# Reordering TensorE's stream in a recommendation tower, and fetching one table's last 128 rows with SyncE

**Trace summary.** One profiled execution on the slowest core, in us unless ns is written; L12 is line 12 of the kernel. 1 busy time (PEld: TensorE's weight loads), 2 busy tenths in 40 slices (PEclk: granted clock), 3 DMA queues, 4 the chain that ended last, 5 costly groups with the idle time before them and its releaser, 6 DMA issues. The chain is left out here.

```text
span 221.5 us, 4930 instructions
## 1 busy us (share of the span) xinstructions
PE 190.8 (86%) x2082; PEld 142.4 (64%) x2082; DVE 145.5 (66%) x158; ACT 54.4 (25%) x154; POOL 154.5 (70%) x164
## 2 busy tenths in 40 slices
PE   0087989959849997999799799999999989999996
PEld 0043558845415873785487387988787969679784
DVE  3499999969995099279539909391918373654640
ACT  3200180241301310312142031413131322232324
POOL 4777777777777777777777777777777777777100
PEclk9999999999995999999999999999999999999999
DMA  6759999999896999899699888999815940000000
GB/s 163 196 189 359 378 270 278 277 187 368 270 223 125 251 359 269 177 295 333 137 206 405 179 132 350 199 214 346 178 19 173 325 92 10 10 7 9 3 3 0
DMA packets 36477, 44.12 MB, mean 199 GB/s; under 512 B 26684, under 2 KB 30024, under 8 KB 33224
## 3 DMA queue, kind: packets, MB, share of 16 engines
q1 hardware_dynamic: 30800, 41.36, 64.3%
q0 software_dynamic: 5120, 1.32, 5.9%
q10 hardware_dynamic: 536, 1.13, 1.6%
HBM read 38.52 MB, written 5.28 MB: 198 GB/s over the span
## 5 line engine op out<-in xcount | busy, mean ns | idle before, releaser
L337 POOL DMA_INDIRECT e_nat<-in_tbl_dram,ids x160 | 154.3, 964 | 51.1 <-issue 48.5
L516 DVE TENSOR_TENSOR prod<-x_odd,bank 128x1024 f32<-128x1024 f32 (+2 forms) x31 | 45.4, 1526 | 32.7 <-issue 28.3
L516 DVE TENSOR_TENSOR prod<-x_even,bank 128x1024 f32<-128x1024 f32 (+1 forms) x30 | 45.3, 1572 | 25.4 <-issue 25.0
L624 PE MATMUL bank<-prod,c_all 128*32 128x128 f32 (+1 forms) x960 | 48.3, 317 | 11.8 <-DVE prod L516 11.1
L546 PE MATMUL bank<-late,small_parts 125*64 125x512 bf16 x216 | 34.8, 393 | 16.2 <-DVE late L492 13.4
L624 PEld LDWEIGHTS bank<-prod,c_all 128*32 128x32 f32 x960 | 26.8, 109 | 27.6 <-DVE prod L516 17.5
L492 DVE TENSOR_SCALAR late<-x_odd,const 125x2048 bf16<-125x2048 f16 x54 | 36.4, 744 | 3.5 <-PE bank L546 2.0
L546 PEld LDWEIGHTS bank<-late,small_parts 125*64 125x64 bf16 x216 | 19.0, 112 | 27.7 <-issue 16.6
L653 PE MATMUL bank<-z,late 128*128 128x128 f32 (+1 forms) x192 | 34.4, 324 | 0.0
L653 PEld LDWEIGHTS bank<-z,late 128*128 128x128 f32 x192 | 28.0, 197 | 4.0 <-ACT z L402 1.2
L670 PE MATMUL bank<-h,late 128*128 128x128 f32 (+1 forms) x192 | 30.6, 312 | 0.0
(11 more groups left out here) (40 smaller groups left out, 104.5 us busy)
## 6 DMA issues: line engine op xcount, KB each, us to landing
x_even<-x_by_f SPq DMA_DIRECT2D x12, 1024.0 KB, 10.8
x_odd<-x_by_f SPq DMA_DIRECT2D x12, 1024.0 KB, 7.6
x_by_f<-x_t SPq DMA_DIRECT2D x32, 160.0 KB
x_nat<-in_r_x_dram SPq DMA_DIRECT2D x8, 624.0 KB, 5.7
e_nat<-in_tbl_dram,ids POOLq DMA_INDIRECT x160, 2.4
x_odd<-idx SPq DMA_DIRECT2D x4, 512.0 KB, 7.1
prod<-in_sel_a_dram SPq DMA_DIRECT2D x1, 1280.0 KB, 11.3
x_odd<-idx ACTq DMA_DIRECT2D x2, 512.0 KB, 4.5
```

What stands on the lines that cost most here:

```text
L337: nc.gpsimd.indirect_dma_start(e_nat[:, g, n * D:(n + 1) * D], None, T[f"tbl_{t}"], bass.IndirectOffsetOnAxis(ap=ids[:, g, t:t + 1], axis= ...
L516: nc.vector.tensor_tensor(into[:, h:h + rows], x[:, h:h + rows], e, ALU.mult).then_inc(prod_ready, 1)
L624: ins = nc.tensor.matmul(zp[32 * q:32 * q + 32, half * W:half * W + wd], c_all[:, k, pair, :], piece[n % NPR][:, pair * wd:(pair + 1) * wd ...
```

**Timings so far.**

| | before |
|---|---|
| time, median of 3 runs | 224.73 us (224.49 to 225.62) |
| time of the profiled execution | 223.32 us |
| its span in the profile | 221.5 us |
| TensorE matmul (PE) busy | 190.8 us, 86% |
| VectorE (DVE) busy | 145.5 us, 66% |
| ScalarE (ACT) busy | 54.4 us, 25% |
| GpSimd (POOL) busy | 154.5 us, 70% |

**Computes.**

```python
e = stack([tbl_t[ids[:, t]] for t in range(16)], axis=1)          # 2048 x 16 x 16
A = repeat(x0, 16, axis=1)                                         # 2048 x 624 x 16
Bm = repeat(e, 39, axis=2).reshape(2048, 624, 16)
z = einsum('bnh,bnd,nk,khd,kd->bkh', A, Bm, alpha, w, hv[..., 0])  # 2048 x 16 x 16
h = concatenate([z.reshape(2048, 256), dense_ctx], axis=1)
h = maximum(h @ W_top1 + b_top1, 0)                                # 272 -> 512
h = maximum(h @ W_top2 + b_top2, 0)                                # 512 -> 256
y = h @ W_top3                                                     # 256 -> 1
```

**Patch.** TensorE's stream gets another order, and the order in which ScalarE empties PSUM and the assignment of scratch banks follow it. Unit 1's transposes and its first two spreads stand between the contractions of unit 0. In each unit but unit 10 the dense layer stands ahead of the last contraction, and in units 1 to 9 the third layer of the unit before stands behind it. The last unit has an order of its own, with both halves of the first layer and the second layer ahead of its second transposes. The last of the one-hot pairs no longer waits for all four of the copies that free its banks before it starts. GpSimd's gather of table 2 for the last 128 samples is dropped; SyncE reads these 128 ids one by one into a register and starts a transfer of one row for each, in nine places between its loads.

```diff
+FETCHED, FETCHES = (STEPS * SUB - 1, 2), [7, 6, 11, 14, 15, 15, 13, 20, 27]
+assert sum(FETCHES) == P and len(FETCHES) == 3 + STEPS - 2
...
 def uses_of(u):
     if u > LAST:
 
         return [("b0", u - 1), ("b1", u - 1), ("y", u - 1)]
-    layers = [("b", u - 1), ("y", u - 1)] if u > 0 else []
-    e = [("e0", u), ("e1", u), ("e2", u)] if u in BY_CHUNK else [("eT", u)]
-    return e + layers + [("a0", u), ("a1", u)]
+    if u == LAST:
+        return [("e0", u), ("b", u - 1), ("e1", u), ("a0", u), ("a1", u), ("e2", u), ("y", u - 1)]
+    if u in BY_CHUNK:
+        return [("e0", u), ("e1", u), ("e2", u), ("b", u - 1), ("y", u - 1), ("a0", u), ("a1", u)]
+    if u == 0:
+        return [("eT", 0), ("eT", 1), ("a0", 0), ("a1", 0)]
+    return ([("eT", u)] if u > 1 else []) + [("b", u - 1), ("a0", u), ("a1", u), ("y", u - 1)]
 
 
 USES = [use for u in range(LAST + 2) for use in uses_of(u)]
+
+BANK_OF = {use: n % NSC for n, use in enumerate(USES)}
+BANK_OF[("b0", LAST)], BANK_OF[("b1", LAST)] = BANK_OF[("e2", LAST)], BANK_OF[("y", LAST - 1)]
+BANK_OF[("y", LAST)] = BANK_OF[("a0", LAST)]
...
     a0, a1, b, y = [(name, u - 1) for name in ("a0", "a1", "b", "y")]
-    if u <= LAST and u not in BY_CHUNK:
-        return [a0, ("eT", u), a1, b, y]
-    if u <= LAST:
-        return [("e0", u), a0, ("e1", u), a1, ("e2", u), b, y]
+    before = [("y", u - 2)] if 2 <= u <= BY_CHUNK[0] else []
+    if u == LAST:
+        return [("e0", u), a0, a1, ("e1", u), b, ("e2", u), y]
+    if u in BY_CHUNK:
+        return before + [("e0", u), a0, ("e1", u), a1, ("e2", u), b, y]
+    if u < LAST:
+        return before + [a0] + ([("eT", u)] if u > 1 else []) + [a1, b]
     return [a0, a1, ("b0", u - 1), ("b1", u - 1), y]
...
+        KEPT_FIRST = (1, 2)
...
+            def fetch(place):
+                g, t = FETCHED
+                n, first = GATHERED.index(t), sum(FETCHES[:place])
+                for p in range(first, first + FETCHES[place]):
+                    row = nc.values_load(ids[p:p + 1, g, t:t + 1], engines=(mybir.EngineType.SP,), min_val=0, max_val=VOCAB[t] - 1,
+                                         skip_runtime_bounds_check_because="the DMA checks its own bounds")
+                    sp.dma_start(e_nat[p:p + 1, g, n * D:(n + 1) * D], T[f"tbl_{t}"][bass.ds(row, 1), :]).then_inc(fetched, 16)
+
             sp.dma_start(ids[:, 0:SUB], ids_rows[:, 0:SUB]).then_inc(ids_in[0], 16)
             sp.dma_start(small[:], T["alpha_and_tables"]).then_inc(small_in, 16)
             sp.dma_start(const[:], T["const"]).then_inc(const_in, 16)
             sp.dma_start(ids[:, SUB:], ids_rows[:, SUB:]).then_inc(ids_in[1], 16)
             sp.dma_start(vectors[:], T["vectors"]).then_inc(vectors_in, 16)
+            sp.wait_ge(ids_in[1], 16)
+            fetch(0)
...
                 load_x(c, 1)
+            fetch(1)
...
             load_x(2, 1)
+            fetch(2)
             for s in (2, 3):
...
                     load_x(c, s)
+                fetch(s + 1)
                 if s + 2 < STEPS:
...
-                        gather(SUB * s + at // P, t, gathered_chunk[u][c])
+                        if (SUB * s + at // P, t) != FETCHED:
+                            gather(SUB * s + at // P, t, gathered_chunk[u][c])
...
-            for g in range(4):
+            for g in KEPT_FIRST + (0, 3):
                 keep(1, g)
             for name, of in emptied_in(0):
                 empty(name, of)
             for g in range(4):
                 keep(2, g)
+            empty("eT", 1)
...
-                if pair > 0 and c == 0:
+                if 0 < pair < NPAIR - 1 and c == 0:
...
-                for g in range(4):
+                for g in (0, 3, 1, 2):
+                    if pair == NPAIR - 1 and c == 0 and g in KEPT_FIRST:
+
+                        pe.wait_ge(oh_kept, 4 * (pair - 1) + KEPT_FIRST.index(g) + 1)
...
+                if u == 1:
+
+                    pe.wait_ge(oh_kept, 4 * (NPAIR - 1) + 1)
...
+                group = SUB * s + at // P
                 for landed in range(c + 1):
-                    pe.wait_ge(gathered_chunk[u][landed], 16 * len(LAST_GATHERS[landed]))
+                    pe.wait_ge(gathered_chunk[u][landed], 16 * sum((group, t) != FETCHED for t in LAST_GATHERS[landed]))
+                    if (group, FETCHED[1]) == FETCHED and FETCHED[1] in LAST_GATHERS[landed]:
+                        pe.wait_ge(fetched, 16 * P)
...
-            def unit(u):
-                first_layer(0, u - 1)
-                transpose_e(u)
-                first_layer(1, u - 1)
-                spread_e(u, 0)
-                spread_e(u, 1)
-                second_layer(u - 1)
-                spread_e(u, 2)
-                contract(0, u)
-                third_layer(u - 1)
-                for k in range(1, NPIECE):
-                    contract(k, u)
-                dense_layer(u)
-
 
             contract(0, 0)
             spread_e(0, 1)
             spread_e(0, 2)
-            for k in range(1, NPIECE):
-                contract(k, 0)
+            transpose_e(1)
+            contract(1, 0)
+            spread_e(1, 0)
+            contract(2, 0)
+            spread_e(1, 1)
+            contract(3, 0)
             dense_layer(0)
+            contract(4, 0)
+
+            def unit(u):
+                first_layer(0, u - 1)
+                if u > 1:
+                    transpose_e(u)
+                first_layer(1, u - 1)
+                if u > 1:
+                    spread_e(u, 0)
+                    spread_e(u, 1)
+                second_layer(u - 1)
+                spread_e(u, 2)
+                for k in range(4):
+                    contract(k, u)
+                dense_layer(u)
+                contract(4, u)
+                third_layer(u - 1)
+
             for u in range(1, BY_CHUNK[0]):
                 unit(u)
-            for u in BY_CHUNK:
-                transpose_chunk(0, u)
-                first_layer(0, u - 1)
-                spread_e(u, 0)
-                first_layer(1, u - 1)
-                transpose_chunk(1, u)
-                contract(0, u)
-                spread_e(u, 1)
-                transpose_chunk(2, u)
-                contract(1, u)
-                spread_e(u, 2)
-                second_layer(u - 1)
-                contract(2, u)
-                contract(3, u)
-                third_layer(u - 1)
-                contract(4, u)
-                dense_layer(u)
+
+
+            u = LAST - 1
+            transpose_chunk(0, u)
+            first_layer(0, u - 1)
+            spread_e(u, 0)
+            first_layer(1, u - 1)
+            transpose_chunk(1, u)
+            contract(0, u)
+            spread_e(u, 1)
+            transpose_chunk(2, u)
+            contract(1, u)
+            spread_e(u, 2)
+            second_layer(u - 1)
+            contract(2, u)
+            contract(3, u)
+            third_layer(u - 1)
+            contract(4, u)
+            dense_layer(u)
+
+            u = LAST
+            transpose_chunk(0, u)
+            first_layer(0, u - 1)
+            first_layer(1, u - 1)
+            spread_e(u, 0)
+            second_layer(u - 1)
+            transpose_chunk(1, u)
+            contract(0, u)
+            spread_e(u, 1)
+            dense_layer(u)
+            contract(1, u)
+            transpose_chunk(2, u)
+            contract(2, u)
+            spread_e(u, 2)
+            contract(3, u)
+            third_layer(u - 1)
+            contract(4, u)
             first_layer(0, LAST)
             first_layer(1, LAST)
             second_layer(LAST)
```

More of the change, by code:

```diff
@@ L230, in interaction_tower @@
         gathered_chunk = {u: [sem(f"gathered{u}_{c}") for c in range(3)] for u in BY_CHUNK}
+        fetched = sem("fetched")
         dense_in = sem("dense_in")
@@ L247, in scratch @@
         def scratch(name, s):
-            n = USES.index((name, s))
-            return n % NSC, n // NSC
+            k = BANK_OF[name, s]
+            return k, sum(BANK_OF[use] == k for use in USES[:USES.index((name, s))])
         idx_dram = nc.dram_tensor("idx16", [NDENSE, B], F16, kind="Internal").ap()
```

**Outcome.** Change in run time: +6.2%.

The changed kernel takes 237.88 us (median of 6 runs, 236.42 to 240.48), beside 225.0 us for the kernel before in the same comparison: a ratio of 1.062, 95% interval 1.057 to 1.067. It is slower by about 13 us. The profiled execution took 237.89 us, with a span of 236.1 us (221.5 us before).

The account below looks back on a forecast made before the run. GpSimd's 160 unbroken gathers and TensorE, 86% busy, were taken to pace the kernel. Most of the early gain was expected lost to gathers, leaving about 1.0 us: 224.7 - 1.0 = 223.7 us, range 221.0 to 225.7.

Parts of the forecast that it names:

- should fit between its loads, unpriced here: SyncE's queue: the row fetches were expected to fit between its loads; no time was put on them.
- The rival: Loads of x, triggered 3 us sooner, delay unit 8's gathers, or SyncE's 128 fetches delay those loads: about 226.5 us; slower 0.20.
- The early gain: Border of units 0 and 1: unit 1's transposes and spreads inside unit 0's waits, that unit ending some 5 us earlier.
- the limit at unit 9: Unit 9's needed gather starts at 179.9 us, lands at 182.3; transposes stood at 183.94, leaving at most 1.6 us of lead.
- its products would start about 1 us later: Last unit: second layer ahead of the second transposes, so products start about 1 us later behind the unit's start.
- The forecast of 1.0 us: Whole kernel: about 1.0 us left as gain after the gathers' limit and the last unit's new order.
- 1.6 us of lead: From unit 9 on, at most 1.6 us; the last unit then starts near 202.5 instead of 204.1 us.
- the dense layer that leaves the tail: Tail of the last unit: the dense layer leaves it, set beside the later products; no size of its own.
- The gather that was taken out: GpSimd: dropping this gather shortens a chain that no longer ends last; no gain was given for it.

**Why the prediction was wrong.**

The forecast was 223.7 us, a little faster; the kernel took 237.9 us. The main cause is that SyncE needs about 0.95 us for each row that it fetches by an id (0.97 us in the last place), 122 us for 128 rows, and can't finish in time: its last row was issued at 215.05 us, TensorE had come to the last unit at 207.10 us and stood still for 8.92 us. With the fetch alone in the kernel before, the time was 238.5 us; with the new order alone it was 224.8 us, the kernel before being at 224.6. The order alone is not what cost the time.

**The step that failed.** The prediction said that SyncE's row fetches "should fit between its loads, unpriced here", and so put them at nothing. The free time could have been read from the timeline of SyncE's queue in the kernel before, here from the loads of step 2 to those of step 7:

```profile
76.50 2.76 SPq L277 DMA_DIRECT2D x_even<-x_by_f  x3
89.75 3.21 SPq L272 DMA_DIRECT2D x_by_f<-x_t  x4
...
93.92 2.27 SPq L277 DMA_DIRECT2D x_odd<-x_by_f  x3
108.50 2.81 SPq L272 DMA_DIRECT2D x_by_f<-x_t  x4
...
112.36 2.34 SPq L277 DMA_DIRECT2D x_even<-x_by_f  x3
127.26 2.71 SPq L272 DMA_DIRECT2D x_by_f<-x_t  x4
130.08 2.49 SPq L277 DMA_DIRECT2D x_odd<-x_by_f  x3
140.47 5.92 SPq L272 DMA_DIRECT2D x_by_f<-x_t  x4
146.57 3.88 SPq L277 DMA_DIRECT2D x_even<-x_by_f  x3
167.62 3.88 SPq L277 DMA_DIRECT2D x_odd<-x_by_f  x3
```

From the end of SyncE's loads of one step of x to its next transfer there were 10.5, 12.3, 12.6, 7.9 and 17.2 us. Into these the change puts 14, 15, 15, 13 and 20 rows, which took 13.4, 14.1, 14.6, 12.2 and 19.6 us. Each place overran by some 2 to 4 us, and the delay is carried on, because one queue issues everything in order: the loads of x were 6.3 us late at step 2 and 18.5 us late at step 7. Behind the last load there had been 32.5 us up to the last unit (171.5 to 204.0 us), enough for 27 rows; begun at 188.9 us they were not in time.

**Why a row is dear.** With row numbers fixed in the program, a row took 0.32 us and the kernel 229.6 us. So the read of the id into a register, which SyncE has to end before it can issue the transfer, is 0.65 us of the 0.97 us; the read instruction itself shows a median of 0.51 us. The Trainium skill, page "DMA: Bandwidth & Descriptors", section "Latency and other measured facts", puts the floor of a `tensor_load` at about 600 ns. The instruction itself goes below that in this trace, with 0.47 us at the least and 0.51 us in the median; what it adds to a row, 0.65 us, is near it.

**How 13 us came together.** In the two traced executions (237.89 us, and 223.39 us with the order alone) the changed kernel's span is 14.5 us longer: it came to the last unit 3.8 us later (207.10 against 203.30), waited 8.9 us, and went through the last unit up to the third layer in 17.5 instead of 15.7 us, since the granted clock was 0.50 behind the wait and 16 first-layer matmuls took 3.62 us there. With the last 27 rows in one transfer the kernel took 227.7 us, so about 10 of the 13 us hang on that last place.

Of the 3.8 us, 3.0 us arose in unit 3. TensorE came to that unit at 105.35 us and waited 6.1 us for its gathers. That used up an early start and no more, as the transposes stood at 111.48 us, with the order alone at 111.37. But the granted clock fell to 0.67 in the wait and to 0.50 behind it: eight first-layer matmuls took 2.82 instead of 1.89 us. It fell to 0.50 once more at the unit's end (129 to 131 us), as it had one unit earlier with the order alone (107 to 109 us), and unit 4's transposes stood at 133.02 instead of 129.91 us. The late loads of x are not shown to be the cause of this wait: the last landing of unit 3's gathers is at 111.44 us in the trace, in the kernel before it was at 110.65 us. TensorE came 5.5 us sooner than before to gathers that landed 0.8 us later.

**The rival was named, but missed the largest part.** The prediction's strongest other side was that the fetches hold up the loads of x, at 226.5 us. They did hold them up, by 6.3 to 18.5 us. What was left of the loss with the last 27 rows in one transfer, 2.9 us over the order alone, is near what this rival had; how much of it comes through the loads is not shown. The prediction missed that the last unit also waits for the fetch itself.

**The early gain was there and was lost to the gathers, as forecast, but sooner.** Unit 1 was to end some 5 us sooner; in the changed kernel unit 2's transposes stood at 86.26 us, 5.8 us sooner than before. With the order alone it was only 0.9 us, as unit 1's transposes now waited 4.9 us for their gathers. The prediction looked for the limit at unit 9, by a landing 2.4 us after a gather's start. That held for unit 9's last gather in the kernel before (2.5 us), but the median of 2.4 us rests on 30 of the 160 gathers, those of units 9 to 11. At unit 3 there was hardly any lead to win: in the kernel before its last gather started at 105.00 us and landed at 110.65 us, 0.2 us ahead of the transposes at 110.82.

**The last unit's order.** The prediction said that its products would start about 1 us later behind the unit's start. With the order alone they did, 3.45 us behind it instead of 2.56. The forecast of 1.0 us, out of 1.6 us of lead, allowed for a last unit 0.6 us longer, though the dense layer that leaves the tail had no price in it; from its first transposes to the first layer of its own network the unit took 11.6 us, before 10.9 us, so 0.7 us longer. What fell short was the lead: the last unit began 0.66 us sooner (203.30 against 203.96) and not 1.6. Unit 9 did wait for its gathers, 0.23 us, but the last of them started at 180.81 us, 0.9 us later than in the trace of the kernel before. The order came out at 0.998 of the time before, with an interval of 0.994 to 1.003.

**The gather that was taken out.** GpSimd started its last gather at 204.27 us, 0.6 us sooner than before, and TensorE came to the last unit only at 207.10. That the chain of gathers no longer ends last was right for the changed kernel, though SyncE's fetch and not TensorE's order was the reason.

**What to carry to other kernels.**

An engine that looks idle still has to be priced per instruction: multiply the cost of one row by the count, and set it against each free gap of that queue, not against the sum. Here SyncE's queue handed every overrun on to all that stood behind it, so that the loads of x came 6.3 us late at step 2 and 18.5 us late at step 7. A transfer whose address comes from a register pays for the read ahead of it; here that was two thirds of the row's cost. And moving work into the waits of one engine gained nothing here (0.998 of the time before), where the arrival of the gathered rows set the pace.

**What the runs showed that was not expected.**

A time to landing is not one number. In the kernel before, unit 9's ten gathers landed between 2.5 and 7.9 us after their start, and unit 3's last one after 5.65 us, beside a median of 2.4 us. What lengthens it is not settled by these runs. At unit 8 it goes with the late loads of x: in the three traces in which SyncE reads ids, those of step 6 were issued at 163.1 to 163.2 us, and the last landing of unit 8's gathers that the trace holds is 8.3 to 8.8 us after the start of the last one; in the four others, with the loads at 146.6 to 148.7 us, it is 2.4 to 4.4 us. At unit 3 it does not: 5.8 and 8.4 us in the changed kernel and with the last 27 rows in one transfer, but also 6.9 us with fixed addresses, where the loads came early.

The rows also helped once: in the changed kernel unit 1's transposes stood at 61.07 us with a wait of 0.70 us, with the order alone at 63.65 us with 4.87 us, at a time when SyncE's six rows had pushed the loads of the weights and of x from 55 to 60 us. With the last 27 rows in one transfer these loads began at 59 us, and the wait was 0.81 us; with fixed addresses, with and without that one transfer, they began at 55 to 56 us, and it was 3.09 and 4.02 us. That fits the moved loads as the reason, but no run moved them alone.
